# Node stage of a graph network: row loads and stores in two parts, x loaded transposed as 64 and 96 rows

**Profiler page.** How to read it: one execution, slowest core, us unless ns; L and a number is a source line. 1 busy time by engine, 2 the same in 40 slices (tenths; PEclk the granted TensorE clock), 3 DMA queues, 4 the chain that set the end, 5 groups by cost and what they waited for, 6 DMA issues and landing times. The chain is left out here.

```text
span 11256.4 us, 241883 instructions
## 1 busy us (share of the span) xinstructions
PE 9065.6 (81%) x58771; PEld 8278.3 (74%) x58771; DVE 8111.4 (72%) x40535; ACT 4477.8 (40%) x17107; POOL 5288.4 (47%) x6680
## 2 busy tenths in 40 slices
PE   6888888878877888799978877888588888749998
PEld 6777777777777777688866666777577777738888
DVE  5666666666666666688878887888688888877777
ACT  4555555555555555333322222333222222212222
POOL 3444444444444444577745554555444444423444
PEclk8888888888888888899999998999888888869999
DMA  2222222222222222233322222222111111111111
GB/s 68 87 87 86 87 88 87 87 87 87 87 87 86 87 87 87 68 77 77 77 61 67 68 68 58 57 57 57 38 39 39 40 39 40 39 32 52 54 54 47
DMA packets 988491, 753.89 MB, mean 67 GB/s; under 512 B 430970, under 2 KB 948478, under 8 KB 988048
## 3 DMA queue, kind: packets, MB, share of 16 engines
q1 hardware_dynamic: 719696, 458.16, 15.2%
q0 software_dynamic: 164352, 162.20, 6.0%
q10 hardware_dynamic: 104000, 129.62, 3.5%
HBM read 362.41 MB, written 392.80 MB: 67 GB/s over the span
## 5 line engine op out<-in xcount | busy, mean ns | idle before, releaser
L742 ACT ACTIVATE nodes_x<-nodes_z 125x161 f32<-125x161 f32 x2400 | 1005.7, 422 | 1379.9 <-DVE nodes_z L666 1377.7
L127 PE MATMUL bank<-ident 128*128 128x128 f32 x10000 | 1472.7, 296 | 97.1 <-PEq L889 58.7
L127 PEld LDWEIGHTS bank<-ident 128*128 128x128 f32 x10000 | 1410.2, 212 | 145.3 <-issue 59.3
L820 PE MATMUL bank<-self_v,nodes_v_t 128*125 128x98 f32 x4800 | 1172.5, 332 | 0.0
L818 PE MATMUL bank<-self_s,nodes_s_t 128*125 128x65 f32 x4800 | 990.1, 294 | 166.3 <-DVE ffn_y L233 158.7
L818 PEld LDWEIGHTS bank<-self_s,nodes_s_t 128*125 128x125 f32 x4800 | 895.1, 226 | 236.4 <-issue 214.1
L666 DVE SCALAR_TENSOR_TENSOR nodes_z<-bank,nodes_z 125x162 f32<-125x162 f32 x2400 | 811.3, 380 | 301.1 <-PE bank L820 296.8
L605 POOL TENSOR_SCALAR nodes_z<-nodes_sum 125x2 f32<-125x2 f32 x400 | 113.6, 284 | 1887.6 <-DVE nodes_sum L656 1887.6
L1209 POOL DMA_INDIRECT table<-edge_new,edge_into_now x600 | 732.8, 1221 | 566.2 <-issue 515.6
L820 PEld LDWEIGHTS bank<-self_v,nodes_v_t 128*125 128x125 f32 x4800 | 882.9, 230 | 0.0
L312 PE MATMUL bank<-ident,ffn_sn 125*65 125x125 f32 x800 | 267.9, 350 | 718.3 <-DVE ffn_sn L214 711.9
(11 more groups left out here) (496 smaller groups left out, 30584.9 us busy)
## 6 DMA issues: line engine op xcount, KB each, us to landing
table<-nodes_z SPq DMA_DIRECT2D x800, 160.2 KB
nodes_z<-rows SPq DMA_DIRECT2D x400, 160.2 KB
table<-nodes_z ACTq DMA_DIRECT2D x400, 160.2 KB
out<-nodes_res ACTq DMA_DIRECT2D x400, 156.2 KB
nodes_v_t<-x_t SPq DMA_DIRECT2D x400, 94.7 KB
edge_dst_row<-dst SPq DMA_DIRECT2D x300, 122.1 KB
ordered<-edge_new SPq DMA_DIRECT2D x200, 160.2 KB
edge_rows<-ordered SPq DMA_DIRECT2D x200, 160.2 KB
```

The source lines that it names most:

```text
L127: pe.matmul(banks[2 * ((n + lead) % LANES) + odd][:, 0:128], w["ident"][:, :], w["ident"][:, :], start=True, stop=True)
L742: ins = act.activation(x3[:, k, :], z[:, l + 1, k, 0:X], ACT.Square, bias=z[:, l + 1, k, MEAN:MEAN + 1], scale=-1.0, accum_out=total[:, l, ...
L820: ins = pe.matmul(banks[2 + n % 2][0:P, o + MEAN:o + A + 1], xv[:, n, c], w[f"self_v{l}"][:, :], start=False, stop=True, skip_group_check= ...
```

**Old kernel.**

| | before |
|---|---|
| time, median of 3 runs | 11259.71 us (11258.41 to 11264.47) |
| span of the profiled execution | 11256.4 us |
| last node rows load issued | 4546.8 us |
| TensorE matmul busy | 9065.6 us (81%) |
| VectorE busy | 8111.4 us (72%) |
| ScalarE busy | 4477.8 us (40%) |
| GpSimd busy | 5288.4 us (47%) |
| mean memory traffic | 67 GB/s |

**Task.**

```python
for l in range(3):                       # self terms of the layers
    y = concat(x[:64] @ Ws[l], x[64:] * Wv[l]) * a + x
    x = (y - mean(y)) / sqrt(var(y) + 1e-5)
x = x + proj_bias                        # attention of a node without edges
s, v = layer_norm(x)
h = silu(s @ f1_s), gate(v @ f1_v, s @ f1_s)
out = layer_norm(h @ f2 * a + x + x_kept)
```

**Change tried.** Each load of rows, and each store of rows to a table or to the output, becomes two transfers, of partitions 0 to 111 and 112 to 124. The transposed load of 65 rows (64 scalars and the column of means) becomes one of the 64 scalars, and that of 97 rows (the column of means and 96 vector components) one of the 96 components. The column of means is zero in the input, and the tiles are set to zero at the start of the stage. The counts that semaphores are waited for follow.

```diff
+SPREAD = 112
...
+def in_two(eng, to, at, done):
+
+    eng.dma_start(to[0:SPREAD], at[0:SPREAD]).then_inc(done, 16)
+    eng.dma_start(to[SPREAD:P], at[SPREAD:P]).then_inc(done, 16)
...
-                sp.dma_start(s0_t[0:VS, n, :].rearrange("f (j p) -> f j p", j=J), x_t[0:VS, rows, :]
+                sp.dma_start(s0_t[0:S, n, :].rearrange("f (j p) -> f j p", j=J), x_t[0:S, rows, :]
                              ).then_inc(x_loaded[n], 16)
-                sp.dma_start(v0_t[0:V + 1, n, :].rearrange("f (j p) -> f j p", j=J), x_t[MEAN:X, rows, :]
+                sp.dma_start(v0_t[1:V + 1, n, :].rearrange("f (j p) -> f j p", j=J), x_t[VS:X, rows, :]
                              ).then_inc(x_loaded[n], 16)
-                sp.dma_start(z[:, 0, tiles(n), :], table_view[0][:, rows, :]).then_inc(x_loaded[n], 16)
+                in_two(sp, z[:, 0, tiles(n), :], table_view[0][:, rows, :], x_loaded[n])
...
-                    sp.dma_start(table_view[l][:, bass.ds(i * T + J * n, J), :], z[:, l, tiles(n), :]
-                                 ).then_inc(stored[l][n], 16)
+                    in_two(sp, table_view[l][:, bass.ds(i * T + J * n, J), :], z[:, l, tiles(n), :], stored[l][n])
...
-                v.wait_ge(x_loaded[n], 48 * i + 48)
+                v.wait_ge(x_loaded[n], 64 * i + 64)
...
-                    v.wait_ge(stored[l + 1][n], 16 * i + 16)
+                    v.wait_ge(stored[l + 1][n], 32 * i + 32)
...
-                act.dma_start(table_view[3][:, bass.ds(i * T + J * n, J), :], z[:, 3, tiles(n), :]
-                              ).then_inc(stored[3][n], 16)
+                in_two(act, table_view[3][:, bass.ds(i * T + J * n, J), :], z[:, 3, tiles(n), :], stored[3][n])
...
-                act.dma_start(out_view[:, bass.ds(i * T + J * n, J), :], res[:, tiles(n), :]
-                              ).then_inc(out_stored[n], 16)
+                in_two(act, out_view[:, bass.ds(i * T + J * n, J), :], res[:, tiles(n), :], out_stored[n])
```

More of the change, by code:

```diff
@@ L568, in _ @@
                 for l in (1, 2, 3):
-                    sp.sem_inc(stored[l][n], 16)
-                sp.sem_inc(out_stored[n], 16)
+                    sp.sem_inc(stored[l][n], 32)
+                sp.sem_inc(out_stored[n], 32)
             sp.wait_ge(ready, 2)
@@ L594, in _ @@
                 for l in (1, 2, 3):
-                    sp.wait_ge(stored[l][n], 16 * rounds + 16)
-                sp.wait_ge(out_stored[n], 16 * rounds + 16)
+                    sp.wait_ge(stored[l][n], 32 * rounds + 32)
+                sp.wait_ge(out_stored[n], 32 * rounds + 32)
         @block.gpsimd
@@ L749, in finish @@
                 act.wait_ge(t["dve"][n], count_at(t, i + 1, "dve", "out_offset"))
-                act.wait_ge(out_stored[n], 16 * i + 16)
+                act.wait_ge(out_stored[n], 32 * i + 32)
                 for j in range(J):
@@ L810, in multiply_rows @@
                     if l == 0:
-                        pe.wait_ge(x_loaded[n], 48 * i + 48)
+                        pe.wait_ge(x_loaded[n], 64 * i + 64)
                     else:
```

**Forecast.** After the late rows load, TensorE was taken to bound the node stage: 400 lanes falling from 11.27 to 8.9 us give 948 us less, later stages unchanged. Predicted 10,310 us, range 10,050 to 10,650.

**Outcome.** The kernel now needs 11.3% less time.

The changed kernel takes 9,994.1 us (median of four runs, 9,982.9 to 9,996.0) against 11,262.1 us: a ratio of 0.8873, 95% interval 0.8863 to 0.8884, or 1,268 us less.

A forecast was written before the change was run, and what follows sets the result against it.

The forecast's parts named there:

- The late load was the brake: Node stage: VectorE's row sum waits for the node-rows load, 862.5 us in all; this 2.16 us a lane goes.
- No transfer capacity is short: Node stage: the 16 DMA engines are 28% busy, so no transfer capacity is short; only one load is late.
- The new issues can be borne: Node stage: five more issues a lane, a short one holding its queue 0.25 us, fit on freed SyncE and ScalarE.
- The forecast's way to slower: SyncE queue held by transfer count: three more at some 0.7 us, net 0.6 us a lane, 11,500 us; slower 0.04.
- 8.9 us a lane: Node stage: new lane time, put between TensorE's 9.04 us and 7.4 us at full clock plus waits among engines.

**Why the prediction was wrong in its size.**

The main cause of the gain is that transfers over few of the 16 DMA engines had filled one of these engines, and no longer do. With the transposed load of 97 rows kept, moving the cut of the row transfers from 112 partitions to 115, with the same bytes in the same number of transfers, brought the time from 10,001 to 11,129 us; and leaving the row transfers whole but taking one row off the 97-row load brought it from 11,264 to 10,160 us. From 1,000 to 3,000 us of the kernel before, some packet of a transfer was under way at every moment; in the changed kernel none was for 33% of that time. That it was one engine is worked out, as the trace lists packets without their engines.

- **The late load was the brake: right as far as it goes.** The forecast was that VectorE's wait for the rows load would go. It fell from 862.5 to 3.7 us, and a lane from 11.27 to 8.13 us. The load was late for the sake of other transfers, though: with 97 rows transposed and the rows load cut at 112 but the stores whole, it still held SyncE for a median of 4.3 us, and the kernel took 10,867 us.
- **"No transfer capacity is short": wrong.** This was read from the 28% mean share of the 16 DMA engines. A mean over 16 engines of 28% is 4.5 busy engines, and a transfer over few of them can fill one while the mean stays low. With the 97-row load made 96 alone, the unchanged rows load issued in a median of 0.26 us in place of 5.9. The Trainium skill, page "DMA: Bandwidth & Descriptors", section "Why a DMA increments its semaphore by 16 and not by 1", states that a transfer uses the largest number of engines up to 16 that divides its outer dimension: one for 97 rows, five for 125 and for 115. By that rule, as an estimate, each of the three slow kernels (11,264, 11,129 and 10,867 us) moved 23.0 KB per us on its fullest engine. The forecast quoted that rule but did not add up the engines' loads. That its direction came out right all the same is luck in this step: the change happened to relieve the engine that was full.
- **The new issues can be borne: right.** Five more transfers a lane take some 0.32 to 0.35 us of issue each, more than the 0.25 us forecast, and SyncE's hold of several microseconds is gone. The forecast's way to slower, that the number of transfers holds the queue at some 0.7 us each, is refuted by the two cuts: at 112 and at 115 the number is the same, and the times are 10,001 and 11,129 us.
- **"8.9 us a lane": the step that failed.** The forecast put the lane 1.5 us above TensorE's work at a full clock, 7.4 us, to hold a clock that stays below full and the waits among engines; no row gave that 1.5 us. Measured: 8.13 us, of which 7.70 us are work, at a mean granted clock of 0.97, and 0.43 us are idle. So the two together took 0.7 us, 0.3 for the clock and 0.4 for the waits, and the term was twice too large. The miss of 0.77 us over 400 lanes is 308 of the 316 us between the forecast of 10,310 and the 9,994 measured. Once the load was in time, the engines hardly waited for each other: between two turns of the loop TensorE was busy for whole stretches of 8 us at clock 1.00, and the idle time left is about what VectorE waits once a round at the turn, 3.5 us over eight lanes, 0.44 us a lane.

Why the gain is larger than the wait: VectorE's wait was 2.16 us a lane, and the lane got 3.14 us shorter. TensorE's idle time fell by 1.80 us a lane, and its work by another 1.34 us, through the clock. Before, stalls of TensorE were followed by stretches at the lower of the clock's two levels: behind a stall of 1.83 us that ended at 1,995 us, the granted clock was 0.50 from 1,996 to 2,002 us, and a pair of 128x250 matmuls in that time took 0.90 us in place of 0.59.

**What to carry to other kernels.**

Add up the bytes that each transfer puts on each DMA engine, over all transfers of a period, and compare the fullest engine with the period; a low mean share of the 16 engines doesn't show that there is room. Cutting 125 partitions at 112 rather than 115, or loading 96 rows rather than 97, was worth a tenth of the time here, and once the fullest engine is below the next limit, easing it further brings little. (The packets here are of 1,000 to 1,312 bytes, so that bytes and packets are not told apart as the measure.) Where stalls also lower TensorE's clock, count the gain as the idle time that goes plus what the work takes less at the higher clock; here the lane ended 0.7 us above the busiest engine's 7.4 us at full clock.

**What the runs showed of the hardware that was not expected.**

A transfer can be held at issue for its neighbours' sake: the 160 KB rows load, unchanged, held SyncE for a median of 5.9 us behind a 97-row load and for 0.26 us behind one of 96 rows. The mean share of the DMA engines was 28% while, for 2,000 us, not a moment passed without a packet under way.

VectorE's wait at the turn of the loop, where a round of eight lanes ends and the next begins, changes with the transfers too. With the row transfers whole and 96 rows transposed, the waits of the kernel read:

```profile
engine line waited for: us in total, times, longest us
...
DVE ffn_y L233 <- issue: 275.8, 49, 6.0
```

That is 5.6 us a turn against 3.5 in the changed kernel. TensorE's own wait behind it was 239.1 us in place of 145.1, which is 94 of the 166 us by which this kernel is slower than the full change; the rest is about what TensorE waits for VectorE's step behind the row sum, which itself waits for the rows load 122 times, 129.9 us in all:

```profile
PE bank L818 <- DVE ffn_y L233: 239.1, 47, 5.5
...
PE bank L312 <- DVE ffn_sn L214: 78.6, 95, 1.5
```

With the row transfers cut at 112 and 97 rows transposed, VectorE's wait at the turn was 159.2 us over 49 turns, 3.2 us each. The traces show 8,192-byte loads of instructions that start within these waits, two in each of 49 in the changed kernel and one in each of 48 in the kernel with 96 rows transposed alone. But in the three slow kernels none starts within the waits, which are 4.1 to 4.7 us long on average all the same. What VectorE waits for there stays open; it was not tried further.
